# Rotary attention's rotation of the first batch put among the last feed-forward pairs, and its bf16 parts made in groups of four heads

### Which function is being tuned?

```python
x = x + _L0_ffn_ref(_layernorm(x, axis=-1), w_gate, w_up, w_down)      # fp4 feed-forward
x = x + _L0_attn_b_ref(_layernorm(x, axis=-1), Wq, Wkv, Wout, bout)    # rotary attention
...
def _L0_attn_b_ref(x, Wq, Wkv, Wout, bout):       # the stream as 2 sequences of 1024, 16 heads of 8
    q, kv = split(x @ Wq), split(x @ Wkv)         # one projection serves as keys and as values
    q, kv = _apply_rotary(freqs, q), _apply_rotary(freqs, kv)
    att = jnp.einsum('bmd,bnd->bmn', q * SCALE, kv)
    attn = softmax(att, axis=-1)
    out = jnp.einsum('bij,bjd->bid', attn, kv)    # heads merged again
    return out @ Wout + bout
```

### What does the change do?

TensorE transposes layer-norm groups 0 and 1 after the down projection of pair 6 and projects tiles 0 to 3 there and one step later; VectorE rotates them ahead of its last residual addition, tiles 4 and 5 while GpSimd works out the last group's deviations, and 6 and 7 after the last normalization. The bf16 parts of the first sequence are made by groups of four heads: groups 0 and 1 on VectorE (ScalarE copies the queries of group 0), groups 2 and 3 on GpSimd between the first chunks (`split_group`). A quarter of the padding is written where GpSimd waits at the feed-forward's end, taken as tiles 0 to 7 and heads 0 to 7; the rest, the value padding and the bias addition (`add_bias`) follow later. GpSimd rotates the second sequence two tiles per chunk, in chunks 2 to 5, and `POOL_FACTORS` moves accordingly.

```diff
-POOL_FACTORS = {2: 1, 4: 1, 6: 1, 7: 1, 8: 1, 9: 1, 10: 1, 11: 1, 12: 1, 13: 2, 14: 3, 15: 3}
+POOL_FACTORS = {6: 1, 7: 2, 8: 2, 9: 2, 10: 2, 11: 2, 12: 2, 13: 2, 14: 1, 15: 1}
 # TensorE, feed-forward
+                    if f == 0 and p == NT // 2 + 1:
+                        for T in (2, 3):
+                            project(T)
                     if p >= 2:
                         down(p - 2)
+                    if f == 0 and p == NT // 2:
+                        pe.wait_ge(h_ready, NT // 2)
+                        for g in range(2):
+                            ln_transposes(2, g, 2 + g, XN)
+                        for T in (0, 1):
+                            project(T)
 # TensorE, rotary attention
-                for g in range(NG):
-                    if g > 0:
-                        pe.wait_ge(xt_ready[2], g)
-                    ln_transposes(2, g, 7, XN)
...
-                project(range(NT))
+                for T in (4, 5):
+                    project(T)
+                ln_transposes(2, 2, 4, XN)
+                for T in range(6, NI + 4):
+                    project(T)
+                ln_transposes(2, 3, 5, XN)
+                for T in range(NI + 4, NT):
+                    project(T)
...
-                            pe.wait_ge(parts_ready[0], 2)
-                            if b == 1:
-                                pe.wait_ge(parts_ready[1], 1)
+                            if u == 0:
+                                pe.wait_ge(parts_first, 2)
+                            elif u == 1:
+                                pe.wait_ge(parts_second, 1)
+                            else:
+                                pe.wait_ge(parts_pool, min(u - 1, 3))
 # ScalarE, rotary attention
+                evac_xt(2, 2, 4)
+                for T in range(NI, NI + 4):
+                    raw(T)
+                evac_xt(2, 3, 5)
+                for part in range(3):
+                    act.wait_ge(part_done, part + 1)
+                    for n in range(len(QPART)):
+                        if QPART[n] == part:
+                            last = nc.scalar.copy(stack_dest(QST, 0, n), stack_piece(part, 0, 0))
+                    if part < 2:
+                        for T in range(NI + 4 + 2 * part, NI + 6 + 2 * part):
+                            raw(T)
+                last.then_inc(parts_first, 1)
 # VectorE, feed-forward
                         if p // 2 < 3:
                             layer_norm_start(k_ln + 1, p // 2)
+                        elif f == 0:
+                            layer_norm_start(2, 3)
+                            for T in (4, 5):
+                                rotate(T)
+                            dve.wait_ge(rs_ready, rs_count(2, 3))
+                            dve.wait_ge(xn_ready[2], 3 * GROUP)
+                            norm_apply(2, 3)
...
                 for p in pending:
+                    if f == 0 and p == NT // 2 - 1:
+                        dve.wait_ge(b_load, 32 + 80)
+                        for T in range(4):
+                            rotate(T)
                     add_residual(p)
 # VectorE, rotary attention
-                for T in range(NI):
+                for T in (6, 7):
                     rotate(T)
                 dve.wait_ge(qk_ready, NI)
-                src = stack_source(0)
-                round_part = lambda k, t: nc.vector.tensor_copy(PT[k], t).then_inc(part_done, 1)
-                round_part(0, src)
...
+                def parts(g):
+                    n = 3 * g
+                    nc.vector.tensor_copy(stack_part(0, g), stack_source(g)).then_inc(part_done, 1)
+                    dve.wait_ge(part_done, n + 1)
+                    link(tt(stack_rest(), stack_source(g), stack_part(0, g), ALU.subtract))
+                    nc.vector.tensor_copy(stack_part(1, g), stack_rest()).then_inc(part_done, 1)
+                    dve.wait_ge(part_done, n + 2)
+                    link(tt(stack_rest(), stack_rest(), stack_part(1, g), ALU.subtract))
+                    nc.vector.tensor_copy(stack_part(2, g), stack_rest()).then_inc(part_done, 1)
+                    dve.wait_ge(part_done, n + 3)
+                parts(0)
                 for n, part in enumerate(KPART):
-                    last = nc.vector.tensor_copy(stack_dest(KST, 0, n), stack_piece(part, 1))
-                last.then_inc(parts_ready[0], 1)
+                    last = nc.vector.tensor_copy(stack_dest(KST, 0, n), stack_piece(part, 0, 1))
+                last.then_inc(parts_first, 1)
+                parts(1)
+                for q, (stack, of) in enumerate(((QST, QPART), (KST, KPART))):
+                    for n, part in enumerate(of):
+                        last = nc.vector.tensor_copy(stack_dest(stack, 1, n), stack_piece(part, 1, q))
+                last.then_inc(parts_second, 1)
 # GpSimd
+            def pads(tiles, heads):
+                nc.gpsimd.memset(QST[:, tiles, heads, MAXROW:SLOT], 0.0).then_inc(b_pad, 1)
+                nc.gpsimd.memset(KST[:, tiles, heads, MAXROW + 3:SLOT], 0.0).then_inc(b_pad, 1)
+                nc.gpsimd.memset(KST[:, tiles, heads, MAXROW:MAXROW + 3], 1.0).then_inc(b_pad, 1)
...
+                if f == 0:
+                    pool.wait_ge(values_done, 2 + NT * H)
+                    pads(slice(0, NI), slice(0, 2 * HG))
                 if stop > 2 * f + 2:
                     inverse_deviation(2 * f + 2, NG - 1)
...
+                pool.wait_ge(parts_second, 1)
+                nc.gpsimd.memset(VG[:, :, :, :, DH + 1:32], 0.0).then_inc(b_pad, 1)
...
+                pads(slice(0, NI), slice(2 * HG, HB))
+                pool.wait_ge(qk_psum, NT)
+                pool.wait_ge(b_pad, 8)
+                split_group(2)
                 max_rows(0)
                 done = 0
                 for n in range(1, NU * NC):
-                    if n + NI + 1 < NT:
-                        rotate_and_split(n + NI + 1)
+                    if n == 1:
+                        split_group(3)
+                        pads(slice(NI, NT), slice(0, HB))
+                        pool.wait_ge(b_pad, 11)
+                        add_bias()
+                    if 2 <= n < 6:
+                        for T in range(NI + 2 * (n - 2), NI + 2 * (n - 1)):
+                            rotate_and_split(T)
                     for _ in range(POOL_FACTORS.get(n, 0)):
                         both_factors(done)
                         done += 1
```

More of the change, by code:

```diff
@@ L340, in build, with qk_bank @@
         stack = lambda lo: MID[:, lo:lo + 1024].bitcast(BF16).rearrange("p (r s) -> p r s", r=2)
-        QK_BANK = [6, 7, 0, 1]
+        def qk_bank(T):
+            return T % 4 if T < NI else (6, 7, 0, 1)[T % 4]
         KT = [stack(3072), stack(4096)]
@@ L360, in build @@
         nm_ready = sem("nm_ready")
-        parts_ready = [sem("parts_ready0"), sem("parts_ready1")]
+        parts_first = sem("parts_first")
+        parts_second = sem("parts_second")
+        parts_pool = sem("parts_pool")
         vg_ready = sem("vg_ready")
@@ L373, in build, with stack_source, stack_rest, stack_part @@
         bo_psum = sem("bo_psum")
[L375 to L383, removed]
+        def stack_source(g):
+            heads = QK[:, 0:NI, :].rearrange("p t (q c) -> p t q c", q=2)
+            return heads[:, :, :, HG * DH * g:HG * DH * (g + 1)]
+        def stack_rest():
+            return REST[:, 0:2 * NI * HG * DH].rearrange("p (t q c) -> p t q c", t=NI, q=2)
+        def stack_part(part, g):
+            w = 2 * NI * HG * DH
+            return PT[part][:, w * g:w * g + w].rearrange("p (t q c) -> p t q c", t=NI, q=2)
+        def stack_piece(part, g, q):
+            return stack_part(part, g)[:, :, q].rearrange("p t (h d) -> p t h d", h=HG)
+        def stack_dest(stack, g, n):
+            return stack[:, 0:NI, HG * g:HG * g + HG, DH * n:DH * n + DH]
         def attn_plan():
@@ L832, in _, with project @@
                     attend(b * NI + i)
+            def project(T):
+                pe.wait_ge(xt_ready[2], T // GROUP + 1)
+                if T == 0:
+                    pe.wait_ge(b_load, 32 + 80)
+                if T in (2, 3):
+                    pe.wait_ge(xt_ready[2], T - 1)
+                elif 4 <= T < NI:
+                    pe.wait_ge(qk_ready, T - 3)
+                elif T == NI:
+                    pe.wait_ge(x_ready[2], NT)
+                elif NI + 2 <= T < NI + 4:
+                    pe.wait_ge(qk_ready, T - NI + 3)
+                elif T >= NI + 4:
+                    pe.wait_ge(qk_raw, T - NI - 3)
+                mm(bank(qk_bank(T), 2 * D), XNT[:, P * T:P * T + P], BWQ, start=True, stop=True).then_inc(qk_psum, 1)
             def ffn(f):
@@ L931, in rotary_attention @@
                     return
-                pe.wait_ge(b_load, 32 + 80)
-                pe.wait_ge(x_ready[2], NT)
-                for g in range(NG):
-                    if g > 0:
-                        pe.wait_ge(xt_ready[2], g)
```

(69 more changed lines are left out.)

### What did one profiled run look like?

The page is one execution under the profiler, slowest core; times in us unless marked ns, Lnnn a source line. Parts: engine busy times, 40 slices in busy tenths (PEclk is TensorE's granted clock), DMA queues, the critical chain, the costliest instruction groups (busy, mean ns, idle before and its releaser), DMA issues. The chain is left out here.

```text
span 1254.3 us, 19876 instructions
## 1 busy us (share of the span) xinstructions
PE 1033.0 (82%) x6123; PEld 602.0 (48%) x6123; DVE 954.2 (76%) x2438; ACT 649.7 (52%) x1083; POOL 511.4 (41%) x745
## 2 busy tenths in 40 slices
PE   6868989997888994765699999999998656877767
PEld 4456777745667773553222222232222335664545
DVE  5449997738999764978799999999999399671650
ACT  3535455423544542232368898878888513523332
POOL 1226544205654421556444654533557146103330
PEclk9979999998999998886579999999999879888879
DMA  6654222334422201000000001000111000000001
GB/s 172 165 172 129 74 68 67 80 122 135 134 68 68 68 0 64 1 0 1 1 1 18 18 1 35 18 34 18 45 56 36 24 1 1 1 1 1 1 1 34
DMA packets 53367, 60.53 MB, mean 48 GB/s; under 512 B 2042, under 2 KB 48034, under 8 KB 53284
## 3 DMA queue, kind: packets, MB, share of 16 engines
q1 hardware_dynamic: 53284, 59.51, 15.6%
HBM read 40.56 MB, written 18.94 MB: 47 GB/s over the span
## 5 line engine op out<-in xcount | busy, mean ns | idle before, releaser
L1917 DVE TENSOR_REDUCE BIG<-PS 128x1 f32<-128x512 f32 x512 | 319.3, 683 | 28.1 <-PE PS L987 26.6
L1423 ACT ACTIVATE MID<-PS 128x1024 f32<-128x1024 f32 x193 | 192.0, 1025 | 37.3 <-PE PS L997 35.6
L2144 POOL TENSOR_TENSOR MID<-MID 128x256 f32<-128x256 f32 (+1 forms) x128 | 101.5, 796 | 243.0 <-ACT MID L1308 219.3
L987 PE MATMUL PS<-MID 64*128 64x512 bf16 x512 | 165.4, 404 | 7.7 <-DVE BIG L1917 3.3
L771 PE MATMUL PS<-BIG,XNT 128*128 (+4 forms) x384 | 152.9, 510 | 2.5 <-DVE BIG L1781 1.4
L800 PEld LDWEIGHTS PS<-BIG,MID 128*128 128x128 f32 x1152 | 142.9, 197 | 14.6 <-issue 8.1
L800 PE MATMUL PS<-BIG,MID 128*128 (+1 forms) x1152 | 145.8, 282 | 0.2 <-ACT MID L1322 0.2
L1305 ACT ACTIVATE MID<-BIG,GT 128x128 f32 (+13 forms) x112 | 81.1, 724 | 122.8 <-DVE MID L1712 122.2
L997 PE MATMUL PS<-MID 64*128 64x512 bf16 x512 | 126.1, 388 | 2.8 <-ACT MID L1423 2.1
L790 PE MATMUL PS<-CST,MID 128*128 128x128 f32 x576 | 90.1, 285 | 44.9 <-DVE MID L1744 43.8
L1322 ACT COPY MID<-PS 128x512 f32<-128x512 f32 (+3 forms) x192 | 84.5, 474 | 71.7 <-PE PS L790 71.2
(11 more groups left out here) (303 smaller groups left out, 1898.1 us busy)
## 6 DMA issues: line engine op xcount, KB each, us to landing
skew<-MID SPq DMA_DIRECT2D x16, 1024.0 KB, 4.7
MID<-skew SPq DMA_DIRECT2D x16, 1024.0 KB, 5.4
BIG<-sums SPq DMA_DIRECT2D x2, 3584.0 KB, 27.4
MT<-in_L_ffn_up_weights SPq DMA_DIRECT2D x5, 512.0 KB, 3.8
NW<-in_L_ffn_down_weights SPq DMA_DIRECT2D x5, 512.0 KB, 3.6
NW<-in_L_ffn_up_weights SPq DMA_DIRECT2D x4, 512.0 KB, 3.7
MT<-in_L_ffn_down_weights SPq DMA_DIRECT2D x4, 512.0 KB, 3.6
skew<-CST SPq DMA_DIRECT2D x2, 512.0 KB, 4.5
```

The source lines that it names most:

```text
L987: mm(d_bank(D_AT[e]), Q1T[u % 2][rows, h // 2, P * i:P * i + P], KT[u % 2][rows, h // 2, BANK * c:BANK * c + BANK], start=True, stop=True) ...
L1423: nc.scalar.activation(PSLOT[n % NP], slot, ACT.Exp).then_inc(a_left, 1)
L1917: nc.vector.reduce_max(MX[:, u % 2, i, h, c:c + 1], d_bank(n), AX.X).then_inc(d_left, 1)
L2144: ptt(E[:, k, c:c + w], E[:, k, c:c + w], WN[:, T % 2, bass.ds(h, 1), 256 - w:256].rearrange("p o s -> p (o s)"), ALU.mult).then_inc(ew_re ...
```

### What were the times without the change?

| | |
|---|---|
| median of 3 runs | 1252.75 us (1252.25 to 1254.04) |
| profiled execution, its own time | 1256.23 us |
| its span | 1254.3 us |
| busy: PE, DVE, ACT, POOL | 1033.0, 954.2, 649.7, 511.4 us |
| granted TensorE clock, mean | 0.913 |
| 475 to 560 us (feed-forward): PE, DVE, ACT, POOL busy; clock | 49.83, 67.15, 22.15, 36.92; 0.83 |
| 560 to 575 us | 6.13, 8.19, 3.54, 11.18; 0.61 |
| 575 to 590 us | 10.89, 13.64, 1.12, 4.96; 0.61 |
| 590 to 605 us | 5.63, 11.75, 9.56, 14.51; 0.61 |
| 605 to 620 us | 13.03, 12.42, 3.75, 4.96; 0.61 |
| 620 to 660 us | 37.41, 36.82, 24.05, 14.90; 0.71 |
| 700 to 800 us (attention proper) | 95.48, 93.66, 86.56, 53.33; 1.00 |

### Faster or slower?

New time over old: 0.9779, so faster.

| | before | changed |
|---|---|---|
| median of 4 runs | 1253.12 us (1252.25 to 1254.04) | 1225.63 us (1224.39 to 1226.18) |
| ratio | | 0.9779, 95% interval 0.9762 to 0.9796 |
| profiled execution, its span | 1254.3 us | 1224.1 us |
| mean granted TensorE clock | 0.913 | 0.925 |

The kernel became 27.5 us faster. The two profiled executions differ by 30.2 us: 28.0 lie between VectorE's product of the eighth (last) feed-forward pair, the L1855 or L1916 instruction that multiplies gate and up projection, and the first maximum of the attention, and 2.2 lie ahead of that product (it starts at 547.71 and at 545.48 us), where both kernels do the same work. The profiled execution of the kernel before took 1256.23 us, 3.1 more than its median, so the 2.2 us are not counted as gain.

A forecast was written before the change was run, and what follows sets the result against it. VectorE was taken to set most of the 45.0 us between the feed-forward's last residual addition and the attention's first maximum. 1252.75 - 26 + 1 = 1227.7 us; predicted 1227.5 us, range 1221 to 1236.

The forecast's parts named there:

- The idle 5.5 us take rotations 0 to 3, and the residual comes 0.8 us later: Ahead of the last residual: VectorE's idle 5.5 us hold four rotations of about 1.4 us; projections between delay it to 562.6.
- The normalization takes 1.1 us without padding beside it: Feed-forward's end, after GpSimd's deviations: the normalization takes 1.1 us and not 6.5, with no padding beside it.
- Parts and key copies of four heads take about 4.3 us: Before the first stack transposes: a quarter of 12.9 us plus fixed instruction costs, about 4.3 us; transposes start at 575.5.
- Transposes to first maximum some 5.3 us: Start of attention: transposes start at 575.5 and the first maximum comes at about 580.8, just allowed by the second group's parts.
- the 26 forecast: Up to the attention's first maximum: it comes at about 580.8 instead of 606.75, 26 us earlier.
- GpSimd keeps up, 1 us lost: Attention chunks: two butterfly steps of 8.3 us and the maxima rows barely fit into 19.3 us or more; 1 us lost to waits.
- the rival in which it is late in 14 chunks: Attention: GpSimd delivers maxima rows some 2 us late in 14 chunks, eating the 26 us, ending at 1256 us; slower: chance 0.03.
- All later layers only move forward: Attention proper and all later layers: they should only move forward, so the 26 us gain carries to the total.

### Why was the prediction right, and which terms were off?

The main cause, outright: the 27.5 us come from the stretch between the feed-forward's last residual addition and the first maximum of rotary attention, which fell from 45.01 to 16.38 us, by 28.6, while the attention behind it took 377.34 and 377.20 us. The residual itself came 0.6 us later behind the last work that both kernels do alike (VectorE's product of the eighth feed-forward pair), which leaves 28.0 us. Three parts of the change were put back into the changed kernel, each by itself and all at once; alone they cost 24.4 us in this stretch and together 23.6, so they overlap by 0.8:

- **VectorE's idle time filled with rotations: 7.8 us.** With all eight rotations put behind the last normalization the stretch grew by that and the kernel took 1233.4 us instead of 1225.6; VectorE waited 4.50 us for the down projection and 2.08 us for GpSimd's deviations again. Net of 0.3 us by which the rotations delay the residual it is 7.6 us (an estimate). That profile alone would give 5.9, as its residual came 1.9 us sooner; but TensorE's granted clock ahead of the residual was 1.00 in it and 0.88 in all the others.
- **bf16 parts of four heads instead of 16 ahead of the first transposes: 6.9 us.** With the parts whole the kernel took 1233.2 us.
- **GpSimd's padding and bias no longer beside VectorE's work: 9.6 us.** With them put back the kernel took 1238.0 us; four normalizations took 6.13 us instead of 1.11 and one cast 4.67 us instead of 0.43.
- **What is left, 5.0 us when all three are put back** (39.98 against 45.01): by the traces mostly the transposes and projections that the first rotation had to wait for (from the end of the normalization at 572.08 to the first rotation at 575.32, 3.2 us, in the kernel before) and GpSimd's rotation, which no longer runs beside the parts (12.92 us from the first cast to the first transposes, and 10.69 with all three put back, 2.2 us); against them stands a rotation that the bias addition held 0.6 us longer (3.73 against 3.17 us). No run put these two back by themselves, so this share is argued and not shown.

TensorE's granted clock rose with the change from 0.62 to 0.90 in this stretch, and was 0.62 again with all three parts put back. The three costs don't come of it, as they stand in VectorE's own instructions: six rotations of 1.38 us more behind the normalization, 10.60 against 3.79 us for the parts, and 9.3 us in instructions that GpSimd held. From the first stack transposes to the first maximum it took 4.77 us before and 4.67 in the changed kernel. How much of the 3.2 us wait came of the projections' lower clock is open.

The prediction said that VectorE sets this stretch and summed its own instructions. Point by point:

- *The idle 5.5 us take rotations 0 to 3, and the residual comes 0.8 us later.* Right; it came 0.6 us later, 14.62 instead of 14.03 us behind the product of the eighth pair.
- *The normalization takes 1.1 us without padding beside it.* Right, 1.11 us. That the padding was the cause is shown by the run that put it back (6.13 us). The Trainium skill, "SBUF — State Buffer", section "Who interferes with whom", says that VectorE and GpSimd share one pair of ports, and that an operation in a two-port mode and one of GpSimd exclude each other for a whole instruction. The trace agrees: the cast of 0.43 us that began 0.1 us behind the start of the bias addition ended 0.3 us behind its end, after 4.67 us. The prediction did not name the hold by the bias addition, which in the kernel before stretched a rotation's step from 0.43 to 3.17 us; its sum of the new path did not need it.
- *Parts and key copies of four heads take about 4.3 us.* Mis-sized: a quarter of 12.9 plus fixed costs gave 4.3, and the stretch took 3.79; the 12.9 us held 2.3 us that came of GpSimd's work beside it, as with the parts whole and GpSimd idle it took 10.60.
- *Transposes to first maximum some 5.3 us.* It took 4.67, as before (4.77). These two terms (0.5 and 0.6 us) and a rotation sequence that ended 0.9 us sooner make the 2 us by which the gain up to the first maximum, 28.0 us, exceeded the 26 forecast.
- *GpSimd keeps up, 1 us lost.* It kept up and nothing was lost (377.20 against 377.34 us); its shortest wait for the maxima was 2.16 us, so the warning that two butterfly steps barely fit into a chunk was fair, and the rival in which it is late in 14 chunks did not happen.
- *All later layers only move forward.* True of this pair of traces, 270.2 and 270.4 us behind the attention, but not assured: in three of the four variants linear attention took 52.5 to 52.7 us instead of 49.

The forecast gain was 25.2 us and 27.5 came: 2 us of gain too little and 1 us of loss that never came, less about 0.5 us by which the medians moved less than these stretches. That last difference is within the spread of one kernel's runs (1224.39 to 1226.18 us). The total of 1227.5 us was 1.9 us high.

### What carries over to other kernels?

Where two stages meet, list what each engine waits for there and which work of the next stage needs only early tiles: here a stretch of 45 us became one of 16 with the same work, placed and cut otherwise. In these traces a long addition on GpSimd cost VectorE's reductions from PSUM nothing, while long memsets and the addition cost its scalings and casts in SBUF nearly their whole length (5.0 us beside memsets of 3.51 and 3.01, 4.2 beside an addition of 4.49). So look for a place beside reductions for them (here behind the first maximum). Cut a preparation so that only what the first consumer needs is ahead of it, and check in the trace that the engine that inherits the rest still waits for its inputs at every step.

### What did the hardware show that was not expected?

**Which pairs of operations block.** Beside GpSimd's memsets VectorE's tensor_scalar in SBUF was held up (6.13 us for four), while its tensor_tensor with both inputs in SBUF was not: 0.43 us at 572.28 with padding and bias put back, inside a memset that ran from 571.32 to 572.73, and 0.43 us at 558.37 in the changed kernel, beside two memsets that ran from 557.95 to 559.06. Beside GpSimd's tensor_tensor the same tensor_tensor of VectorE was held: in the kernel before, one of 0.43 us took 3.17 beside the bias addition. Timelines of the kernel before

```profile
574.55 4.50 POOL L2234 TENSOR_TENSOR X<-X,BIG 128x2048 f32<-128x2048 f32 x1
...
576.17 3.17 DVE L1881 TENSOR_TENSOR BIG<-BIG 128x256 f32<-128x256 f32 x1
```

and of the changed one, where the same addition stands beside VectorE's maxima, read from PSUM:

```profile
612.20 8.87 DVE L1974 TENSOR_REDUCE BIG<-PS 128x1 f32<-128x512 f32 x14 [1.30 <-PE PS L1017]
```

```profile
612.90 4.60 POOL L2300 TENSOR_TENSOR X<-X,BIG 128x2048 f32<-128x2048 f32 x1
```

The same 14 reductions in the kernel before, where GpSimd was idle from 637.8 to 651.5 us:

```profile
642.46 8.87 DVE L1917 TENSOR_REDUCE BIG<-PS 128x1 f32<-128x512 f32 x14 [1.31 <-PE PS L987]
```

They take 8.87 us with the addition beside them and without it, and the addition takes 4.60 us beside them and 4.50 in the kernel before: neither held the other by more than 0.1 us. The same section of the Trainium skill's page "SBUF — State Buffer" says that a VectorE instruction with two SBUF inputs contends with a GpSimd instruction that reads SBUF and not with one that only writes it, and that tensor_reduce does not contend; the traces agree in all three cases: 0.43 us beside the memsets, 3.17 beside the addition, and 8.87 for the reductions either way.

**The clock's phase moves layers that no edit touches.** Linear attention, far behind the change, took 48.97 us at a granted clock of 0.96 in the changed kernel and 52.53 us at 0.88 with padding and bias put back. Windows of the changed kernel

```profile
1039.39:1088.36 48.97, 39.50 (x219) 30.66 (x219) 40.15 (x157) 19.14 (x49) 3.86 (x9) 0.96 0.00 1
```

and of that variant:

```profile
1048.40:1100.93 52.53, 43.04 (x221) 32.13 (x220) 40.18 (x156) 19.30 (x48) 3.83 (x9) 0.88 0.00 1
```

VectorE's busy time is the same (40.15 and 40.18 us), TensorE's is 3.5 us longer: the part of the stretch granted half speed (1.2 against 2.4 GHz) was larger. The stretches around it ran shorter in the same variants (attention proper by 0.7 to 0.9 us, the feed-forward behind it by 1.0 to 1.1), so that the net behind the first maximum is 1.1 us in this variant. Of the 2.7 us between the 9.64 us that putting back padding and bias cost ahead of the first maximum and the 12.4 us that it cost in all, 1.1 lie there, 0.2 in the stretch from product to residual and 0.9 ahead of the eighth pair's product (546.38 against 545.48), where the kernels do the same; the last 0.6 is the changed kernel's profiled execution (1226.18 us) against its median. Ahead of the change's main stretch the same is seen: with only the rotations put back, the stretch from the product of the eighth pair to the residual took 12.68 us at a granted clock of 1.00, and 14.35 us at 0.88 with all three parts put back, though VectorE and TensorE had the same work. A difference of 1 to 2 us between two such variants should therefore be read by stretches and not by their totals. Why the clock's phase differed in three of the four variants was not tried.
